# Adding the residual of a recurrent mixing layer on TensorE and copying it out on ScalarE

**Trace summary.** One profiled execution on the slowest core, in us unless ns is written; L12 is line 12 of the kernel. 1 busy time (PEld: TensorE's weight loads), 2 busy tenths in 40 slices (PEclk: granted clock), 3 DMA queues, 4 the chain that ended last, 5 costly groups with the idle time before them and its releaser, 6 DMA issues.

```text
span 798.5 us, 10394 instructions
## 1 busy us (share of the span) xinstructions
PE 734.1 (92%) x3513; PEld 356.8 (45%) x3513; DVE 415.0 (52%) x681; ACT 296.5 (37%) x459; POOL 87.3 (11%) x83
## 2 busy tenths in 40 slices
PE   3355669999999999999999999999999999999998
PEld 2335554444444444444444444444444444444443
DVE  6999977853346334733463345434552355333333
ACT  4456664453335333422243223322343335333330
POOL 2689950000000000000000000000000000000000
PEclk9565579999999999999999999999999999999999
DMA  9200005130002000200012000300030000000112
GB/s 316 109 2 0 1 1 181 57 106 0 1 2 106 0 1 0 75 30 0 0 31 74 0 0 0 105 0 0 0 105 0 0 0 1 0 1 8 46 52 105
DMA packets 17095, 30.27 MB, mean 38 GB/s; under 512 B 800, under 2 KB 2984, under 8 KB 17072
## 3 DMA queue, kind: packets, MB, share of 16 engines
q1 hardware_dynamic: 16896, 29.89, 10.8%
q10 hardware_dynamic: 176, 0.09, 0.0%
HBM read 25.78 MB, written 4.19 MB: 38 GB/s over the span
## 4 chain that ended last, share of the span: by engine, by line
PE 81%; POOL 7%; DVE 6%; issue 3%; DMA 2%; ACT 0%; SPq 0%; POOLq 0%; DVEq 0%
PE ps L1132 14%; PE ps L1134 14%; PE ps L1133 14%; PE ps L1089 13%; PE ps L1091 13%; PE ps L1090 13%; POOL arena_s L433 3%; POOL arena_t L418 2%; POOL arena_y L427 1%; DMA xa<-in_x_dram 1%; DVE arena_t L661 1%; DVE arena_t L669 1%; POOL arena_y L439 1%; DVE bn L629 1%; DVE arena_v L941 1%
## 5 line engine op out<-in xcount | busy, mean ns | idle before, releaser
L598 ACT ACTIVATE arena_t<-ps,bias,gsc 128x512 f32<-128x512 f32 x128 | 99.1, 774 | 339.0 <-PE ps L1091 339.0
L941 DVE SCALAR_TENSOR_TENSOR arena_v<-arena_t,scale,arena_v 128x512 f16<-128x512 f32 x128 | 95.0, 750 | 200.8 <-ACT arena_v L602 200.7
L1132 PE MATMUL ps<-arena_y,arena_v 128*128 128x512 f16 x512 | 194.1, 379 | 1.2 <-DVE xa L970 1.1
L1133 PE MATMUL ps<-arena_y,arena_v 128*128 128x512 f16 x512 | 194.0, 379 | 0.0
L1134 PE MATMUL ps<-arena_y,arena_v 128*128 128x512 f16 x512 | 194.0, 379 | 0.0
L1091 PE MATMUL ps<-xh,arena_y 128*128 (+1 forms) x496 | 188.0, 379 | 0.0
L1090 PE MATMUL ps<-xl,arena_y 128*128 (+1 forms) x496 | 188.0, 379 | 0.0
L1089 PE MATMUL ps<-xh,arena_y 128*128 (+1 forms) x496 | 188.0, 379 | 0.0
L970 DVE SCALAR_TENSOR_TENSOR xa<-ps,rwd,xa 128x512 f32<-128x512 f32 x128 | 95.4, 750 | 145.4 <-PE ps L1134 142.7
L602 ACT ACTIVATE arena_v<-arena_t,scale 128x512 f16<-128x512 f32 x128 | 92.4, 722 | 7.5 <-DVE scale L827 1.3
L1132 PEld LDWEIGHTS ps<-arena_y,arena_v 128*128 128x128 f16 (+1 forms) x512 | 50.1, 98 | 63.3 <-DVE xa L970 3.7
(11 more groups left out here) (129 smaller groups left out, 490.6 us busy)
## 6 DMA issues: line engine op xcount, KB each, us to landing
stage<-in_L_ffn_w_dram SPq DMA_DIRECT2D x15, 1024.0 KB, 5.1
arena_v<-in_ctx_dram SPq DMA_DIRECT2D x4, 1024.0 KB, 14.1
out_dram<-xa SPq DMA_DIRECT2D x16, 256.0 KB, 2.0
xa<-in_x_dram SPq DMA_DIRECT2D x3, 1024.0 KB, 12.2
xa<-in_x_dram SPq DMA_DIRECT2D x4, 256.0 KB, 3.8
stage<-in_L_ffn_w_dram SPq DMA_DIRECT2D x4, 256.0 KB, 3.4
arena_t<-in_L_ffn_b_dram SPq DMA_DIRECT2D x2, 256.0 KB, 6.8
b1rows<-in_L_ffn_b_dram ACTq DMA_DIRECT2D x1, 64.0 KB
```

Source lines behind the costliest of these rows:

```text
L598: nc.scalar.activation(g32[:, f, :], psA[f], ACT.Gelu_apprx_tanh, scale=gsc[:, par, f:f + 1], bias=bias[:, par, f:f + 1]).then_inc(g_ready, 1)
L941: nc.vector.scalar_tensor_tensor(hl[:, bass.ds(n, 1), f, :].rearrange("p a t -> p (a t)"), g32[:, f, :], scale[:, par, HID:HID + 1], hh[:, ...
L1132: nc.tensor.matmul(psB[t], hid_h, w2h[:, par, f, :], start=(f == 0), stop=False)
L1133: nc.tensor.matmul(psB[t], hid_h, w2l[:, par, f, :], start=False, stop=False)
```

**Timings so far.**

| | us |
|---|---|
| median of 3 runs | 800.82 |
| lowest, highest | 800.68, 801.24 |
| the profiled execution's own time | 800.26 |
| span of the profiled execution | 798.5 |
| TensorE busy | 734.1 (92%) |
| VectorE busy | 415.0 (52%) |
| ScalarE busy | 296.5 (37%) |
| GpSimd busy | 87.3 (11%) |

**Computes.**

```python
def wkv(time_decay, time_first, k, v):      # a scan over the 256 tokens of each row
    w = -exp(time_decay); u = time_first
    for t in range(T):
        y[t] = (e1 * aa + e2 * v[t]) / (e1 * bb + e2)   # weights of the past and of u + k[t]
        aa, bb = decayed aa + exp(k[t]) * v[t], decayed bb + exp(k[t])

x = x + wkv(time_decay, time_first, layernorm(x), ctx)       # the residual of the change
h = layernorm(x)
logits = h @ gate_w.T
sel = top_k(logits.sum(axis=0), 2)                   # two of eight experts for all tokens
rw = softmax(logits[:, sel])
y_e = gelu(h @ w1[e] + b1[e]) @ w2[e] + b2[e]        # DFF = 2048, e in sel
out = x + sum over e of rw_e * y_e
```

**Modification.** The transposes of y become ordinary fp32 products with the identity, which accumulate onto a first product of the identity with the tile of xa, so that the PSUM bank holds the sum. ScalarE copies the bank to xa and sums its rows, as the first thing in its step. VectorE's residual is gone, and on VectorE the negated mean comes after the product of keys and values.

```diff
@@ -501,6 +501,11 @@
                                      bias=minus_c[:, j:j + 1]).then_inc(k1_ready, 1)
                 nc.scalar.activation(ek[:, j, :], psK[j % 2], ACT.Exp, bias=u_minus_c[:, j:j + 1]).then_inc(keys_ready, 1)
 
+            def residual(t):
+                act.wait_ge(yT_ready, t + 1)
+                nc.scalar.activation(xa[:, t, :], y_bank(t), ACT.Identity,
+                                     accum_out=sm[:, t:t + 1]).then_inc(x1_ready, 1)
+
             def variance_and_inverse(t, u):
 
 
@@ -542,6 +547,8 @@
             nc.scalar.activation(ebonus[:, :], bonus[:, :], ACT.Exp).then_inc(c_bonus, 1)
             first_rstd(1)
             for s in range(STEPS):
+                if at(s, LAG_RESIDUAL) is not None:
+                    residual(at(s, LAG_RESIDUAL))
                 if at(s, LAG_HIGH) is not None:
                     high(at(s, LAG_HIGH))
                 if at(s, 0) is not None:
@@ -670,12 +677,6 @@
                                                ebonus[:, j:j + 1], padded(sv, j)[:, :, 0:T],
                                                ALU.mult, ALU.add).then_inc(num_done, 1)
 
-            def residual(t):
-
-                dve.wait_ge(yT_ready, t + 1)
-                nc.vector.scalar_tensor_tensor(xa[:, t, :], y_bank(t), 1.0, xa[:, t, :], ALU.mult, ALU.add,
-                                               accum_out=sm[:, t:t + 1]).then_inc(x1_ready, 1)
-
             def minus_second_mean(t):
                 dve.wait_ge(x1_ready, t + 1)
                 nc.vector.tensor_scalar(nm[:, t:t + 1], sm[:, t:t + 1], -1.0 / C, None, ALU.mult).then_inc(nm_ready, 1)
@@ -737,14 +738,11 @@
                     statistics(n)
 
                 t, u = at(s, LAG_RESIDUAL), at(s, LAG_STATES)
-                if t is not None:
-                    residual(t)
                 if u is not None:
                     starting_state(u)
+                    terms(u)
                 if t is not None:
                     minus_second_mean(t)
-                if u is not None:
-                    terms(u)
                 if n < TILES:
                     aggregate(n)
                 if at(s, LAG_LOW) is not None:
@@ -1016,8 +1014,10 @@
                     pe.wait_ge(y_done, g * CT + CT)
                 if y_bank(t) is psY:
                     wait(pe, x1_ready, t)
+                nc.tensor.matmul(y_bank(t), ident[:, :], xa[:, t, :], start=True, stop=False)
                 for k in range(CT):
-                    last = nc.tensor.transpose(y_bank(t)[:, k * P:(k + 1) * P], yT[:, g, k, j * P:(j + 1) * P], ident[:, :])
+                    last = nc.tensor.matmul(y_bank(t)[:, k * P:(k + 1) * P], yT[:, g, k, j * P:(j + 1) * P],
+                                            ident[:, :], start=False, stop=(k == CT - 1))
                 last.then_inc(yT_ready, 1)
 
             def turn_x(t):
```

**After the run.** The edit hardly moved the run time (+0.26%).

| | before | after |
|---|---|---|
| median, 17 runs each, us | 800.82 | 802.90 |
| lowest, highest, us | 799.84, 801.95 | 802.04, 803.97 |
| the profiled execution's own time, us | 800.26 | 802.34 |
| span of the profiled execution, us | 798.5 | 800.4 |

The ratio of after to before is 1.0026, with a 95% interval of 1.0019 to 1.0033: 2.1 us more. The prediction was 806.3 us.

What follows compares the result with a forecast made beforehand. The prediction took GpSimd's work as the steady step's true limit and ScalarE as full in the tail. It summed 0 (VectorE) + 2 (TensorE) + 3.5 (ScalarE) = +5.5 us on 800.8 to 806.3 us, range 798.5 to 814 us.

Steps and rivals of the forecast that it cites:

- The direction: Whole kernel: slower, with a chance of 0.77, against 0.13 for faster and 0.10 for the same.
- VectorE's freed time comes back as nothing: Steady part: removing VectorE's residual, 0.67 us a step, gives nearly nothing back, as earlier scans hold up more GpSimd work.
- the 2 us that TensorE was to cost in the steady part: Steady part: longer fp32 products put TensorE 1 us over the step at the lower clock, hidden at full; 2 us in all.
- the 3.5 us of ScalarE in the tail: Tail: ScalarE, already full at 1.75 us a tile, gains 0.8 us for four or five tiles, +3.5 us.
- the true limit: Steady part: GpSimd's work, which the change leaves alone, sets the step of 5.37 us.
- The strongest case for the other side: Steady part: VectorE sets the step, so 0.7 us comes off some nine steps, ending at 798.0 us; chance of faster 0.13.
- The estimate of the work: TensorE, lower clock: 1.7 us for the identity product and as much for four products replacing transposes of 1.06 us.
- The sum: Whole kernel: 0 + 2 + 3.5 = +5.5 us on 800.8, so 806.3 us.

**Why the prediction was wrong.**

The direction was right, and so was the step that VectorE's freed time comes back as nothing. The size was not: +5.5 us were forecast and +2.1 us measured. Two terms failed: the 2 us that TensorE was to cost in the steady part measured nothing, and the 3.5 us of ScalarE in the tail were 2.46 us, set by TensorE and ScalarE together.

**The main cause of the loss** is the end of the first stage's pipeline, where the last tiles pass through after the scans are over. There a tile took 1.75 us before and takes 2.43 us now. TensorE needs 2.43 us a tile (0.86 us the identity product, 0.89 us the four products, 0.21 us the router, 0.47 us the next transposes, from start to start in the trace), and ScalarE needs 2.33 us. Both limits were raised, and either alone makes the step longer: with the copy given to VectorE and the products kept the step was 2.43 us and the kernel took 803.61 us (before: 801.04 us on that chip); with the transposes back, no addition of x and the copy on ScalarE it was 2.33 us and 803.50 us. With the last four tiles handled as before, the step was 1.75 us and the kernel took 800.68 us. TensorE's limit holds only where it has no lead: in the changed kernel with half of GpSimd's ratio left out it entered the tail ahead, and the step was ScalarE's 2.32 us.

**Point by point:**

- *Nothing back from VectorE's 0.67 us a step.* Right. The steady step stayed at 5.36 us. VectorE's first scan began earlier and waited 0.85 us for GpSimd's ratio to end; its recorded time rose from 1.27 to 1.93 us, the 0.66 us that the residual had taken. The step is a ring of instructions on the two engines that take turns: the two scans (1.08 and 1.15 us after the wait), the rest of GpSimd's normalisation (0.41), VectorE's combination of states (0.54), then GpSimd's denominator (1.03) and ratio (1.15), 5.36 us in all. That they exclude each other is read from the rows (the normalisation takes 2.65 us beside the scans and 0.77 us in the tail, without them); no run took the scans away. With half of the ratio left out, the step of the changed kernel fell to 4.86 us, and that of the kernel before only to 5.28 us. So the kernel before had about 0.1 us to spare on VectorE and the changed one at least 0.5 us, which nothing uses. The prediction called GpSimd's work the true limit; it is one part of the ring, and VectorE's scans and combination are the other. The strongest case for the other side, VectorE as the limit of the steady step, is refuted by this. The Trainium skill, "SBUF — State Buffer", section "Who interferes with whom", says that a VectorE instruction with two SBUF inputs contends with a GpSimd instruction that reads SBUF, and that one with at most one SBUF input doesn't, outside the modes in which VectorE uses both ports. This trace agrees: the scans, with both inputs in SBUF, wait, while the residual, with one input in PSUM, took 0.67 to 0.68 us in every steady step of the kernel before, beside a GpSimd that was never idle.

- *TensorE loses 2 us in the steady part because of the lower clock.* This step failed. The estimate of the work came out close: at the lower clock (0.52 granted from 43.8 to 47.3 us), once early in the changed kernel, the next instruction started 1.87 us after the identity product and 1.60 us after the four others, where 1.7 us each were forecast. That was in part luck, since the forecast subtracted 0.38 us, a row at full clock, from 0.80 us, a row at the lower one. But the granted clock in the stretch from 75 to 102 us was 0.93 of full speed in the profiled execution of the changed kernel, against 0.56 before (0.94 with the products and VectorE's copy, 0.61 with transposes and ScalarE's copy). TensorE was busy for 17.98 of the 26.90 us of that stretch, waited for GpSimd in each step (1.84 us at 86.03 us), and did not hold them: they took 5.36 us as before, and the changed kernel reached the tail 0.2 us ahead. The term measured 0 us. What the products would cost in a steady part at the lower clock throughout, no run shows.

- *ScalarE loses 0.8 us a tile in the tail, four or five tiles, +3.5 us.* This step failed too: the place was right, but the term was too large and named only one of the two engines. Copy and read-out are recorded with 0.58 and 0.19 us, but from start to start they lengthened ScalarE's step by 0.58 us (1.75 to 2.33 us), and TensorE's limit made that 0.68 us. Three gaps between tiles grew by 0.67 to 0.69 us, one by 0.32 us, one by 0.1 us and one not at all: 2.46 us in sum. So fewer tiles counted in full than forecast: the first three gaps were 1.89, 2.05 and 2.29 us in the kernel before, and ScalarE waited there for TensorE's transposes (0.44 and 0.43 us at 106.94 and 109.23 us), so that it had room for a part of the copy. TensorE's added work was costed in the steady part alone and never in the tail, where it holds the step; that is a gap in the mechanism, but leaving it out made the forecast smaller, not larger.

- *The sum.* 0 + 0 + 2.46 us, less the lead of 0.2 us with which the changed kernel reached the tail, makes 2.2 us, against 2.1 us measured.

**What to carry to other kernels.**

When work leaves an engine that is busy all the time, first look at what its instructions are waiting for while they count as busy: an instruction held up by another engine's can be recorded as longer, and then absorbs the time that was freed, as the scan did here that went from 1.27 to 1.93 us. Cost the end of a pipeline on its own, and add up each engine's work per tile there, since an engine with room in the steady part can have none at the end (TensorE was busy for 17.98 of 26.90 us there and for 8.12 of 8.20 us in the tail). When two engines both show no gap, the chain of waits may name only one of them, as it named ScalarE here, and only taking each one's load away in turn shows whether the other holds the same step.

**What the runs showed of the hardware.**

The same stretch of the pipeline ran at a granted clock of 0.56 and 0.61 in two kernels that only transpose y, and at 0.93 and 0.94 in kernels that add the fp32 products, although the step itself stayed between 5.36 and 5.42 us in all four. These are profiles of one execution each; the clock of the whole execution varied from 0.944 to 0.983 in runs of the kernel before alone, with no difference in its time, and from 0.968 to 0.989 in runs of the changed one. So in the profiled executions the added products were partly paid for by faster transposes: 0.66 us for four of them in the changed kernel's steady steps, where they had mostly taken 1.1 us. At full clock the fp32 identity product on 512 columns took 0.86 us from its start to that of the next instruction, and four fp32 products of 128 columns took 0.89 us, where four transposes of the same size took 0.47 us. The Trainium skill, "FP8 and Floating Point Precision", section "TensorE Precision Notes", says that a true fp32 product takes four passes through the array. This trace agrees: 4 x 512 columns at 2.4 GHz, the full clock, are 0.85 us, against 0.86 us.
